# A gated attention and FFN kernel on eight cores: output copy, spread and normalisation placed earlier in each step, and the last tile's shifted half made on TensorE

### Which function is being tuned?

```python
def layer(x, wqkv, qs, ksc, wo, lg, lb, w1, b1, w2, b2):      # two of these, after a cross-attention
    h = shift_token(x)                    # the second half of the features comes from the token before
    q, k, v = heads(split(h @ wqkv))      # 8 heads of 64
    q, k = rotary_xpos(l2norm(q) * qs, l2norm(k) * ksc)
    o = local_attention(q, k, v)          # windows of 128: each sees itself and the one before
    x = x + o @ wo
    h = shift_token(x)
    h = layernorm(h) * lg + lb
    a, g = split(h @ w1 + b1)             # 682 hidden columns each
    return x + (a * gelu(g)) @ w2 + b2
x = x + tanh(g_xattn) * linear_cross_attention(layernorm(x), ctx)
x = x + tanh(g_ffn) * layer1(layer0(layernorm(x)))            # x is (4, 1024, 256), float32
```

### Which lines change?

In each step ScalarE copies the attention's output before it rounds the next keys, TensorE spreads the inverse row sums before it transposes the next keys (into bank 2, no longer bank 4, so that its wait for the queries' parts is gone), and VectorE inverts the sums before it adds to the state, and normalises the output before it splits the keys. The shifted half of the last tile comes from two products on TensorE with a shifted identity, in bank 4, in place of three transfers. `contract` of group 0 goes by hidden pieces: the first three for both tiles, then the transposes of group 1's normalised tiles, then the last three. VectorE's list in the last tile's stage is reordered to suit (statistics of tiles 3 and 4 ahead, the last tile's addition behind piece 1, group 1's normalisation between pieces 3 and 4, its scaling behind gate 5), and the two weight splits of the next layer stand behind group 1's pieces 0 and 1 instead of ahead of piece 0.

```diff
--- before.py
+++ after.py
@@ -183,7 +183,8 @@
         NMAX = GMAX * P
-        shifted = sb("shifted", [P, T, P])
+        shifted = sb("shifted", [P, T - 1, P])
+        shift_w = sb("shift_w", [P, P])
         fst = sb("fst", [P, GMAX, 2, 6])
         fmv = sb("fmv", [P, GMAX, 2])
         fve = sb("fve", [P, GMAX])
@@ -242,7 +243,8 @@
         d_kv_rows = sem("d_kv_rows")
         d_ident = sem("d_ident")
         d_tab1 = sem("d_tab1")
-        d_shifted = [sem(f"d_shifted{t}") for t in range(T)]
+        d_shift_w, shifted_last = sems("d_shift_w shifted_last")
+        d_shifted = [sem(f"d_shifted{t}") for t in range(T - 1)]
         consts_set, vp_ones, column_zeroed, tanh_done, folded, tab_ready = sems(
             "consts_set vp_ones column_zeroed tanh_done folded tab_ready")
...
@@ -330,8 +332,11 @@
         def out_bank(t):
             return ps[6] if t + 2 < T else ps[4]
+        def shifted_of(t):
+            return shifted[:, t, :] if t + 1 < T else ps[4][:, D:D + P]
+
         def linv_bank(t):
-            return ps[4] if t + 1 < T else ps[3]
+            return ps[2] if t + 1 < T else ps[3]
         def xT_bank(k):
@@ -432,12 +437,13 @@
             load_qkv_weights(0)
             load_own()
+            sp.dma_start(shift_w[:, 1:P], ident_in[:, 0:P - 1]).then_inc(d_shift_w, 16)
             sp.dma_start(tab[:, 0, :, :, :, :], tables_in).then_inc(d_tab, 16)
             load_output_weights(0)
             load_ffn_weights(0)
             sp.dma_start(tab[:, 1, :, :, :, :], tables_in).then_inc(d_tab1, 16)
             for l in range(LAYERS):
-                for t in range(1, T):
+                for t in range(1, T - 1):
                     load_shifted(l, t)
                     if t == T - 3 and l + 1 < LAYERS:
@@ -445,6 +451,7 @@
                         load_qkv_weights(l + 1)
                 if l + 1 < LAYERS:
+                    sp.wait_ge(x_attn, q_before(l, T - 1) + 1)
                     load_output_weights(l + 1)
                     sp.wait_ge(x_ready, T + OWN * (l + 1))
                     load_ffn_weights(l + 1)
@@ -574,7 +581,7 @@
                 for t in GROUPS[g]:
                     pool.wait_ge(hn_ready, q_before(l, t) + 1)
-                    if t + 1 < T:
+                    if t + 2 < T:
                         pool.wait_ge(d_shifted[t + 1], (l + 1) * 48)
                     pool.tensor_tensor(state[:, t, :], state[:, t, :], row("b2", D, l * D), ALU.add).then_inc(b2_added, 1)
@@ -762,8 +769,8 @@
                 if t + 2 < T:
                     copy_hT(l, t + 2)
                 round_q(l, t + 1)
+                copy_o(l, t)
                 round_k(l, t + 1)
-                copy_o(l, t)
                 round_o(l, t)
                 if t + 2 < T:
                     square_k(l, t + 2)
@@ -1137,10 +1144,8 @@
                     else:
                         transpose_h(l, t + 2, v_ready, kv_before(l, t + 1) + 1)
                 weigh(l, t, 1)
+                spread_linv(l, t)
                 transpose_k(l, t + 1)
-                pe.wait_ge(q_hi, q_before(l, t + 1) + 1)
-                pe.wait_ge(q_lo, q_before(l, t + 1) + 1)
-                spread_linv(l, t)
                 if t + 2 < T:
                     project_k(l, t + 2)
@@ -1169,15 +1174,30 @@
                                            start=(c == n == 0), stop=(c == DC - 1 and n == 2))
                     mm.then_inc(expanded, 1)
+            def shift_last(l):
+
+                t = T - 1
+                pe.wait_ge(d_shift_w, 16)
+                pe.wait_ge(ones_set, 2)
+                pe.wait_ge(x_attn, q_before(l, t) + 1)
+                pe.matmul(shifted_of(t), shift_w[:, :], state[:, t, P:D], start=True, stop=True)
+                mm = pe.matmul(shifted_of(t)[0:1, :], ident[:, P - 1:P], state[:, t - 1, P:D], start=True, stop=True)
+                mm.then_inc(shifted_last, 1)
+
+            def contract_pieces(l, g, tiles, pieces):
+
+                for m in pieces:
+                    pe.wait_ge(hid_lo, (l * NG + g) * NM + m + 1)
+                    for j in tiles:
+                        for k, (a, b) in enumerate(HALF_SPLIT):
+                            mm = pe.matmul(output_bank(GROUPS[g][j]), (hidh, hidl)[a][0:MW[m], m, j * P:(j + 1) * P],
+                                           w2_s[b][0:MW[m], m, :], start=(m == k == 0), stop=(m == NM - 1 and k == 2))
+                        if m == NM - 1:
+                            mm.then_inc(contracted, 1)
+
             def contract(l, g, j):
-
-                t = GROUPS[g][j]
-                for m in range(NM):
-                    pe.wait_ge(hid_lo, (l * NG + g) * NM + m + 1)
-                    for k, (a, b) in enumerate(HALF_SPLIT):
-                        mm = pe.matmul(output_bank(t), (hidh, hidl)[a][0:MW[m], m, j * P:(j + 1) * P],
-                                       w2_s[b][0:MW[m], m, :], start=(m == k == 0), stop=(m == NM - 1 and k == 2))
-                mm.then_inc(contracted, 1)
+                contract_pieces(l, g, (j,), range(NM))
+
             keep_clock(15)
             transpose_h(0, 0, None, 0)
@@ -1220,12 +1240,13 @@
                 pe.wait_ge(x_attn, q_before(l, t))
                 project_out(l, t)
                 expand(l, 0, 4)
+                shift_last(l)
                 expand(l, 0, 5)
                 pe.wait_ge(w2_split, (l + 1) * NM)
-                contract(l, 0, 0)
-                contract(l, 0, 1)
-                pe.wait_ge(x_attn, q_before(l, t) + 1)
+                pe.wait_ge(hid_lo, l * NG * NM + NM // 2)
+                contract_pieces(l, 0, (0, 1), range(NM // 2))
                 transpose_hn(l, 1)
+                contract_pieces(l, 0, (0, 1), range(NM // 2, NM))
                 more = l + 1 < LAYERS
                 for m in range(NM):
@@ -1262,6 +1283,7 @@
         def _(dve):
             dve.memset(mean_w[:, :], 1.0 / D).then_inc(means_set, 1)
             dve.memset(ones[:, :], 1.0).then_inc(ones_set, 1)
+            dve.memset(shift_w[:, 0:1], 0.0).then_inc(ones_set, 1)
             dve.memset(vp[:, :, P:KVC], 1.0).then_inc(vp_ones, 1)
             def moments(t, k, src):
@@ -1552,8 +1574,8 @@
                     t = GROUPS[g][j]
                     dve.wait_ge(x_attn, q_before(l, t) + 1)
                     dve.bn_stats(fst[:, j, 0, :], state[:, t, 0:P]).then_inc(ffn_stats, 1)
-                    dve.wait_ge(d_shifted[t], (l + 1) * 48)
-                    dve.bn_stats(fst[:, j, 1, :], shifted[:, t, :]).then_inc(ffn_stats, 1)
+                    dve.wait_ge(*((d_shifted[t], (l + 1) * 48) if t + 1 < T else (shifted_last, l + 1)))
+                    dve.bn_stats(fst[:, j, 1, :], shifted_of(t)).then_inc(ffn_stats, 1)
             def group_var(l, g):
                 n, before = len(GROUPS[g]), q_before(l, GROUPS[g][0])
@@ -1570,7 +1592,7 @@
                 for j, t in enumerate(GROUPS[g]):
                     dve.tensor_scalar(hn[:, j, 0:P], state[:, t, 0:P], fmv[:, j, 0:1], frs[:, j:j + 1],
                                       ALU.subtract, ALU.mult)
-                    dve.tensor_scalar(hn[:, j, P:D], shifted[:, t, :], fmv[:, j, 0:1], frs[:, j:j + 1],
+                    dve.tensor_scalar(hn[:, j, P:D], shifted_of(t), fmv[:, j, 0:1], frs[:, j:j + 1],
                                       ALU.subtract, ALU.mult).then_inc(hn_ready, 1)
             def step(l, t):
@@ -1580,20 +1602,20 @@
                 row_max(l, t, 1)
                 normalise_keys(l, t + 1)
                 rotate_queries(l, t + 1)
+                invert_sums(l, t)
                 if t > 1:
                     add_to_state(l, t - 1)
                 if t == T - 2:
                     tile_stats(l, 0, (0, 1))
                     group_var(l, 0)
-                invert_sums(l, t)
                 sum_q(l, t + 1)
                 if t == T - 2:
                     group_apply(l, 0)
                 if t + 2 < T:
                     split_hT(l, t + 2)
                 split_q(l, t + 1)
+                normalise_o(l, t)
                 split_k(l, t + 1)
-                normalise_o(l, t)
                 if t + 2 < T:
                     split_oT(l, t)
@@ -1700,34 +1722,32 @@
                 add_to_state(l, t - 1)
                 invert_sums(l, t)
                 copy_pT(l, t, 1)
+                tile_stats(l, 1, (0, 1))
                 normalise_o(l, t)
                 gate(l, 0, 0)
                 split_oT(l, t)
                 split_hid(l, 0, 0)
-                for m in (1, 2):
-                    gate(l, 0, m)
-                    split_hid(l, 0, m)
+                gate(l, 0, 1)
+                split_hid(l, 0, 1)
                 add_to_state(l, t)
-                tile_stats(l, 1, (0, 1))
-                for m in (3, 4):
-                    gate(l, 0, m)
-                    split_hid(l, 0, m)
+                gate(l, 0, 2)
+                split_hid(l, 0, 2)
                 tile_stats(l, 1, (2,))
                 group_var(l, 1)
+                gate(l, 0, 3)
```

(17 more changed lines are left out.)

### Where does the old version spend its time?

The page is one execution under the profiler, slowest core; times in us unless marked ns, Lnnn a source line. Parts: engine busy times, 40 slices in busy tenths (PEclk is TensorE's granted clock), DMA queues, the critical chain, the costliest instruction groups (busy, mean ns, idle before and its releaser), DMA issues.

```text
span 293.1 us, 5622 instructions; the slowest of 8 cores (289.0 to 293.1 us)
## 1 busy us (share of the span) xinstructions
PE 258.3 (88%) x1928; PEld 222.7 (76%) x1928; DVE 213.0 (73%) x617; ACT 163.6 (56%) x395; POOL 129.2 (44%) x134
## 2 busy tenths in 40 slices
PE   0798999779899999899977998989999989977996
PEld 0576799567587888688976988867888868967985
DVE  0468886979978788995739547678797998675561
ACT  1225862155788787857443543668797967631430
POOL 1022296435858585791051026293949484012000
PEclk9997999979999999999959999999999999997999
DMA  6999860000000000150110000530000000000101
GB/s 55 235 326 316 283 157 2 0 0 2 3 0 11 0 11 1 30 197 11 21 62 1 0 2 0 168 121 0 11 1 11 2 9 12 2 11 0 36 0 56
DMA packets 9763, 15.89 MB, mean 54 GB/s; under 512 B 1454, under 2 KB 7483, under 8 KB 9736
## 3 DMA queue, kind: packets, MB, share of 16 engines
q1 hardware_dynamic: 9592, 15.40, 18.5%
q0 software_dynamic: 144, 0.13, 0.6%
HBM read 14.35 MB, written 0.66 MB: 51 GB/s over the span
## 4 chain that ended last, share of the span: by engine, by line
PE 59%; DVE 17%; ACT 9%; issue 6%; DMA 3%; SPq 2%; POOL 2%; DVEq 0%; ACTq 0%; POOLq 0%
PE ps L1021 10%; PE ps L1168 8%; PE ps L1096 6%; PE ps L1041 6%; PE ps L1178 6%; PE ps L1079 5%; PE ps L1114 4%; PE ps L1067 4%; DVE ps L1627 3%; DMA xq<-x_seq 3%; ACT probs L733 2%; PE ps L950 2%; ACT hidh L813 2%; PE ps L974 2%; PE ps L1105 2%
## 5 line engine op out<-in xcount | busy, mean ns | idle before, releaser
L528 POOL TENSOR_TENSOR rn<-ssum,minus_half 128x8 f32<-128x8 f32 x21 | 34.5, 1641 | 56.8 <-DVE ssum L1460 56.6
L1021 PE MATMUL ps<-attn_hi_sb,xT 128*128 128x512 f32 x128 | 44.9, 406 | 0.7 <-DVE xT L1441 0.7
L733 ACT ACTIVATE probs<-probs,minus_max 128x256 f32<-128x256 f32 x80 | 39.7, 498 | 8.5 <-DVE minus_max L1522 8.5
L1522 DVE CUSTOM_DVE_ANT_0 probs<-ps,mask_sb,rn 128x256 f32<-128x256 f32 x80 | 33.8, 479 | 2.0 <-PE ps L1067 2.0
L1168 PE MATMUL ps<-hnTh,w_hi 128*114 128x256 f32 (+3 forms) x96 | 30.4, 317 | 4.2 <-DVE hnTl L1619 3.1
L1168 PE MATMUL ps<-hnTh,w_lo 128*114 128x256 f32 (+3 forms) x96 | 29.6, 309 | 0.0
L1168 PE MATMUL ps<-hnTl,w_hi 128*114 128x256 f32 (+3 forms) x96 | 29.6, 308 | 0.0
L1021 PEld LDWEIGHTS ps<-attn_hi_sb,xT 128*128 128x128 f32 x128 | 24.1, 188 | 6.9 <-issue 0.7
L1021 PE MATMUL ps<-attn_lo_sb,xT 128*128 128x512 f32 x64 | 25.2, 394 | 0.0
L1079 PE MATMUL ps<-ident,probs 128*128 128x128 f32 x160 | 23.3, 277 | 1.7 <-ACT probs L733 0.3
L1041 PE MATMUL ps<-ident,rot 128*128 128x128 f32 x132 | 20.0, 294 | 4.8 <-ACT sq L711 3.8
(11 more groups left out here) (166 smaller groups left out, 685.4 us busy)
## 6 DMA issues: line engine op xcount, KB each, us to landing
attn_w<-wqkv SPq DMA_DIRECT2D x2, 1536.0 KB, 10.8
w_flat<-w SPq DMA_DIRECT2D x2, 1364.0 KB
tab<-tables SPq DMA_DIRECT2D x2, 768.0 KB, 14.0
w_in<-w SPq DMA_DIRECT2D x2, 570.0 KB
xq<-x_seq SPq DMA_DIRECT2D x8, 128.0 KB, 7.2
attn_w<-wo SPq DMA_DIRECT2D x2, 512.0 KB, 9.9
rows<-rows SPq DMA_DIRECT2D x1, 769.0 KB, 9.3
state<-x_own SPq DMA_DIRECT2D x1, 768.0 KB, 16.2
```

The costliest lines, as they stand in the source:

```text
L528: pool.tensor_tensor(rn[:, t % 2, c], ssum[:, n % 2, c], minus_half[:, 0:H], ALU.pow).then_inc(inverted, 1)
L733: act.activation(probs[:, a, i, :], probs[:, a, i, :], ACT.Exp, scale=-1.0, bias=minus_max[:, t % 2, h:h + 1], accum_out=lsum[:, t % 2, h: ...
L1021: mm = pe.matmul(bank[:, :], xT[:, a, c, at:at + P], wqkv_s[b][:, c, i * INNER:(i + 1) * INNER], start=(c == n == 0), stop=(c == DC - 1 an ...
L1522: dve.tensor_tensor_reduce(out=probs[:, a, i, :], in0=score_of(a, i), in1=mask, scale=rn[:, t % 2, H + h:H + h + 1], scalar=-MASKED, op0=A ...
```

### How fast was the old version?

| what | value |
|---|---|
| median of 3 runs | 295.41 us (294.9 to 295.53) |
| profiled execution | 294.9 us |
| span of its slowest core | 293.1 us (cores 289.0 to 293.1 us) |
| TensorE busy | 258.3 us (88%) |
| VectorE busy | 213.0 us (73%) |
| ScalarE busy | 163.6 us (56%) |
| GpSimd busy | 129.2 us (44%) |
| chain that ended last | TensorE 59%, VectorE 17%, ScalarE 9% |

### Did it help?

Faster: a run takes 1.7% less time than it did.

The kernel after the change takes 290.18 us (median of 4 runs, 289.85 to 290.42) against 295.15 us before (294.64 to 295.53): a ratio of 0.983, 95% interval 0.981 to 0.985. It is 5.0 us faster. The prediction had 287.7 us, a gain of 7.7 us.

What follows compares the result with a forecast made beforehand. It took TensorE as nearly always busy in a step, with waits chained through the softmax, and idle at the FFN groups' joins. Gains of 0.7 + 6.0 + 1.0 = 7.7 us took 295.41 to 287.7 us, range 284.5 to 291.8.

Steps and rivals of the forecast that it cites:

- the join of the two FFN groups in layer 1: Where layer 1's FFN groups join: TensorE's waits (1.64, 1.72 us) and about 1 us of slow products shrink, gaining 3.0 us.
- the second of its two joins: Layer 0's join of the FFN groups, counted like layer 1's: 3.0 us in each layer, 6.0 us together.
- The third term: Layer 0: 2.35 us of weight splits no longer hold up group 1's first gate; part comes back, gain 1.0 us.
- The steps: Softmax chain: output split leaves the row maximum's way (0.6 us), later scores take most back; 0.1 us each, 0.7 us.
- The shift product: Last tile's shifted half: two products cost TensorE a few tenths and end the wait for three transfers.
- The way in which the kernel was to become slower: Later keys delay scores 0.6 us per step and VectorE, awaiting the last tile's addition, moves the wait: 297.0 us; slower 0.04.

### Why was the prediction right in direction and too large in size?

The kernel became 5.0 us faster, 295.15 to 290.18 us. The prediction said 7.7 us, to 287.7 us, within a range of 284.5 to 291.8 us. The mechanism was right in layer 1 and failed in layer 0, which it had counted at the same 3.0 us. In what follows a ratio is the time divided by that of the kernel before on the same chip, and the kernel after the change has 0.983.

**The main cause of the gain is the join of the two FFN groups in layer 1.** There group 1's tiles are now transposed between the third and fourth hidden piece of group 0, and scaled, rounded and split under the last pieces. TensorE's waits of 1.64 and 1.72 us became one of 0.95 us, and the half-speed products behind the first wait (0.41 us each) went. From the product of tile 4's output with its weights to the end of group 1's expansions the mean over the cores fell from 40.12 to 37.06 us. The prediction had put 3.0 us on this, and 3.06 us was measured. That the two agree so closely is in part luck: on the four cores that had the full clock there before, the stretch won 2.2 us, and on the four that had the low clock 3.7 to 4.6 us, 3.7 on the slowest core. The gain needs two parts of the change together. With group 0's contraction again tile by tile the kernel took 298.58 us (ratio 1.009), slower than before the change. With the last tile's shifted half again made by transfers it took 294.71 us (ratio 0.996), and most of the gain was gone.

**The step of the prediction that failed is the second of its two joins: it counted 3.0 us in layer 0 as in layer 1, and it lost 0.25 us** (41.15 to 41.40 us over the same stretch). Only there ScalarE rounds the next layer's attention weights, 2.94 us, and they stood in its list ahead of the rounding of group 1's normalised tiles. Before the change TensorE was still contracting and transposing then, and the weights cost nothing: ScalarE, done with them, idled 3.98 us before it could round the tiles. After it TensorE was done first and waited 1.85 us, and the first stretch of expansions then ran at the low clock on seven cores of eight. In the mean the expansions started 1.54 us earlier and took 1.79 us longer. Both figures are one low-clock stretch that moved: before, seven cores had it in the contraction, and the one core at full clock started its expansions only 0.1 us later than all do now. Two runs show both halves. With the tiles rounded ahead of the weights the kernel took 287.22 us (ratio 0.972), the expansion started 2.0 us earlier, and the stretch took 38.39 us. With eight spare products on TensorE in the wait and nothing moved, the kernel took 289.03 us (ratio 0.976), and the expansions started at the same place and took 14.49 us in place of 15.97. The prediction carried layer 1's waits over to layer 0, and did not name what ScalarE had in its list at this place.

**The third term, 1.0 us for taking 2.35 us of weight splits out of the way of group 1's first gate, came out as nothing.** Before the change the gate stood directly behind the splits, but what TensorE lost by it was one wait of 0.6 us ahead of group 1's third piece (0.96 us on one core). After the change the gate waits 2.94 us for TensorE, and the splits, now behind pieces 0 and 1, cost it waits of 0.22 and 0.42 us ahead of the fourth and fifth piece, where layer 1, without splits, has none: what was freed came back whole, where the prediction had expected part of it back. With the splits put back ahead of the gate, the kernel took 290.05 us (ratio 0.982), no different from the kernel after.

**The steps came as forecast.** The prediction had a VectorE split 0.6 us out of the way of the next row maximum, later scores taking most of it back, and 0.1 us left for each of seven steps, 0.7 us in all. The period of a step fell from 14.18 to 14.02 us, and the row maximum now waits 0.68 us for the scores. With the steps alone put back the time was 292.06 us (ratio 0.988, 0.982 to 0.993), an interval that includes the kernel after, so the time alone does not show it. By the traces the steps are worth about 0.7 us.

**The shift product was under-rated.** The prediction gave it a cost of a few tenths and no price for the transfers. The cost was right: the products take TensorE 0.38 us in a layer. With the transfers back the last tile's statistics wait 1.67 us for them on VectorE, ahead of gates 3 to 5, and the kernel is 3.9 us slower by the ratios (0.996 against 0.983). So the product was no small aid but a condition of the new order, as VectorE's list now has these statistics directly behind gate 2.

The terms as measured in the mean over the cores are 3.1 us for layer 1's join, some 0.7 us for the steps, a loss of 0.25 us for layer 0's join, and nothing for the splits. The metric goes by the slowest core, and its span in the two profiles (two different cores) fell by 4.8 us, 293.1 to 288.3 us: 3.7 us in layer 1's join, 0.7 us in layer 0's (42.1 to 41.4 us, since the slowest core of before had the low clock from 148 to 154 us, in its contraction), 0.6 us from layer 0's last expansion to tile 4's output in layer 1, less 0.2 us at the start. Of that 0.6 us the steps explain 0.4; the other 0.16 us no run took apart.

The way in which the kernel was to become slower, VectorE waiting for the last tile's addition and moving the whole wait, shows only as a wait of 0.47 us ahead of the addition, and layer 1's join became shorter all the same.

### What carries over to other kernels?

When a change lets one engine reach a point earlier, read the lists of all the others at that point, separately for every layer or pass: work that was free behind the old wait (here 2.94 us of weight rounding on ScalarE) becomes the new wait. Price an idle stretch of TensorE together with the products that follow it, since the clock may fall there, as it did here on seven cores of eight. A reordering that puts a late input's consumer earlier must be measured together with what makes that input early: here one half alone (the new order with the contraction as it was) was slower than neither.

### What did the runs show of the hardware?

In layer 0 after the change TensorE waited 0.95 us up to 150.60 and 1.85 us up to 153.43, with one microsecond of products between, and its granted clock fell from 1.0 to 0.5 in the second wait or at the expansions' start on seven of eight cores; the level is 1.2 GHz of 2.4 GHz, and 128x384 products took 0.53 us in place of 0.34 us. The eighth core kept the full clock (14.48 us of expansions, against 15.95 to 16.37). Sixteen 128x128 instructions, 1.95 us, in the place of the second wait kept it at 1.0 on all eight. In layer 1, with the wait of 0.95 us alone, it stayed at 1.0 on all eight too. The Trainium skill, "TensorE: Matmul & The Clock Gate", section "What's actually happening", lists the same two levels, a full one and an idle one at half of it; this trace agrees, with 0.32 us from one product to the next against 0.17 us.

The low clock also made one kernel's cores unlike each other: before the change, layer 1's stretch up to the expansions took 25.6 us on four cores and 27.1 to 28.0 us on four, with the same instructions. In layer 0 it was one core against seven. The variant without the wait of 1.85 us, its tiles rounded ahead of the weights, had 38.37 to 38.40 us for layer 0's stretch to the end of the expansions on all eight, where the kernel after has 39.9 to 41.8. The metric, being the slowest core's, pays for the worst of them.
